# Stacking queries and keys for cross-attention with one transfer for both channel halves

## What was changed

One transfer takes one part of both channel halves into one slot: on the partition side it reads the two halves of a partition as one run, and head 2h+c becomes half c of head pair h (the columns of the weights are permuted on the host to fit). Per batch 12 transfers take the place of 24; all are issued by SyncE, in another order. GpSimd splits the queries before the second key half.

```diff
-        STACKED = 6 * CC * 16
+        STACKED = 6 * 16
...
-                def spread(dst, part, slots, parts, c, done):
-                    n = part.shape[3]
+                def spread(dst, part, slots, parts, done):
+
+                    n = CC * part.shape[3]
                     for slot in slots:
                         row = 16 * slot
-                        heads8 = dst[row:row + 16, r, 8 * c * n:8 * (c + 1) * n].rearrange("p (h n) -> p h n", h=8)
-                        sp.dma_start(heads8, part[:, parts, c]).then_inc(done, 16)
+                        heads = dst[row:row + 16, r, 0:8 * n].rearrange("p (h n) -> p h n", h=8)
+                        sp.dma_start(heads, part[:, parts].rearrange("p c n -> p (c n)")).then_inc(done, 16)
 
                 until(st_summed, 12 * (b - 2))
                 until(s_summed, 8 * (b - 2))
-                until(k_high, CC * b + 1)
-                spread(k_st, k_part, (0, 2, 5), 0, 0, k_stacked)
-                until(k_mid, CC * b + 1)
-                spread(k_st, k_part, (1, 4), 1, 0, k_stacked)
-                until(k_low, CC * b + 1)
-                spread(k_st, k_part, (3,), 2, 0, k_stacked)
                 until(q_high, b + 1)
-                for c in range(CC):
-                    spread(q_st, q_part, (0, 1, 3), 0, c, q_stacked)
+                spread(q_st, q_part, (0, 1, 3), 0, q_stacked)
+                until(k_high, CC * (b + 1))
+                spread(k_st, k_part, (0, 2, 5), 0, k_stacked)
                 until(q_mid, b + 1)
-                for c in range(CC):
-                    spread(q_st, q_part, (2, 4), 1, c, q_stacked)
+                spread(q_st, q_part, (2, 4), 1, q_stacked)
                 until(q_low, b + 1)
-                for c in range(CC):
-                    spread(q_st, q_part, (5,), 2, c, q_stacked)
+                spread(q_st, q_part, (5,), 2, q_stacked)
                 until(k_mid, CC * (b + 1))
-                spread(k_st, k_part, (1, 4), 1, 1, k_stacked)
+                spread(k_st, k_part, (1, 4), 1, k_stacked)
                 until(k_low, CC * (b + 1))
-                spread(k_st, k_part, (3,), 2, 1, k_stacked)
+                spread(k_st, k_part, (3,), 2, k_stacked)
...
                 if more_than(b, 1):
+                    split_q(b + 1)
                     split_k(b + 1, 1)
-                    split_q(b + 1)
...
-            def stack_second(b, r):
-
-                after(act, st_summed, 12 * (b - 2))
-                after(act, s_summed, 8 * (b - 2))
-                act.wait_ge(k_high, CC * (b + 1))
-                for slot in (0, 2, 5):
-                    half = k_st[16 * slot:16 * slot + 16, r, 8 * S:16 * S].rearrange("p (h n) -> p h n", h=8)
-                    act.dma_start(half, k_part[:, 0, 1]).then_inc(k_stacked, 16)
...
-                    if t == 0 and more_than(b, 1):
-                        stack_second(b + 1, (b + 1) % 3)
```

More of the change, by code:

```diff
@@ L1306, in _ @@
                 if b == 0:
-                    stack_second(0, 0)
                     for c in range(3):
@@ L1986, in by_channel @@
     def by_channel(v):
-        return v.reshape(*v.shape[:-1], CC, NH // CC, 16).swapaxes(-1, -2).reshape(v.shape)
+        return np.moveaxis(v.reshape(*v.shape[:-1], NH // CC, CC, 16), -3, -1).reshape(v.shape)
     def halves(v):
```

## The program it belongs to

```python
def _L0_xattn_ref(query, key_value, Wq, bq, Wk, bk, Wv, bv, Wo, bo):
    NUM_HEADS = 16
    D = Cq // H                      # 16 channels per head
    q = (query @ Wq + bq).reshape(B, Nq, H, D).transpose(0, 2, 1, 3)
    k = (key_value @ Wk + bk).reshape(B, Nkv, H, D).transpose(0, 2, 1, 3)
    v = (key_value @ Wv + bv).reshape(B, Nkv, H, D).transpose(0, 2, 1, 3)
    attn = jnp.einsum('bhqd,bhkd->bhqk', q, k) * scale
    attn = jnp.clip(attn, -CLAMP, CLAMP)
    attn = jax.nn.softmax(attn, axis=-1)
    x = jnp.einsum('bhqk,bhkd->bqhd', attn, v).reshape(B, Nq, Cq)
    return x @ Wo + bo

x = x + _L0_xattn_ref(_layernorm(x, axis=-1), ctx_768, ...)
```

## The kernel as it stood

| | us |
|---|---|
| median of 3 runs (lowest, highest) | 1589.32 (1586.36, 1596.78) |
| the profiled execution | 1587.71, span 1585.9 |
| TensorE matmul busy | 1348.2 (85%) |
| VectorE busy | 988.1 (62%) |
| GpSimd busy | 799.7 (50%) |
| ScalarE busy | 579.4 (37%) |

### Its profile

One profiled execution on the slowest core, in us unless ns is written; L12 is line 12 of the kernel. 1 busy time (PEld: TensorE's weight loads), 2 busy tenths in 40 slices (PEclk: granted clock), 3 DMA queues, 4 the chain that ended last, 5 costly groups with the idle time before them and its releaser, 6 DMA issues. The chain is left out here.

```text
span 1585.9 us, 31778 instructions
## 1 busy us (share of the span) xinstructions
PE 1348.2 (85%) x9914; PEld 906.4 (57%) x9915; DVE 988.1 (62%) x2297; ACT 579.4 (37%) x1420; POOL 799.7 (50%) x1138
## 2 busy tenths in 40 slices
PE   4788777778855899898999999999984899999996
PEld 2455555545533566666666666666652466666664
DVE  2687987897750678787877877788874122222221
ACT  1333333323311455454545545555542122212221
POOL 3234633553344557676766777777764122222222
PEclk9999999999965899999989999999996899999999
DMA  4994000000004555555555555555541223223222
GB/s 150 283 286 127 1 1 1 0 0 1 1 0 71 87 99 115 110 118 108 118 108 112 121 117 114 95 114 122 122 105 40 41 48 46 43 44 46 46 44 23
DMA packets 180331, 128.03 MB, mean 81 GB/s; under 512 B 69010, under 2 KB 173090, under 8 KB 180194
## 3 DMA queue, kind: packets, MB, share of 16 engines
q1 hardware_dynamic: 154066, 103.35, 28.3%
q0 software_dynamic: 12304, 14.10, 6.0%
q10 hardware_dynamic: 13824, 8.88, 3.4%
HBM read 36.10 MB, written 44.83 MB: 51 GB/s over the span
## 5 line engine op out<-in xcount | busy, mean ns | idle before, releaser
L1372 DVE TENSOR_REDUCE neg_raw<-bank_s 100x2 f32<-100x722 f32 x256 | 230.3, 900 | 72.1 <-PE bank_s L1566 71.5
L1243 ACT ACTIVATE prob<-bank_st 120x400 f32<-120x400 f32 (+1 forms) x384 | 166.5, 513 | 187.7 <-PE bank_st L1585 187.7
L1907 POOL DMA_INDIRECT out<-result,target x57 | 88.2, 1547 | 267.0 <-DVE result L1881 263.9
L1383 DVE TENSOR_SCALAR bank_st<-bank_st 120x400 f32<-120x400 f32 (+1 forms) x384 | 196.4, 572 | 0.0
L751 PE MATMUL bank_l<-q_heads,k 128*100 128x192 f32 (+4 forms) x512 | 120.6, 375 | 65.4 <-DVE attn L565 52.2
L1892 DVE TENSOR_TENSOR hidden<-silu,ebank_v 128x512 f32<-128x512 f32 x57 | 39.2, 687 | 196.9 <-PE ebank_v L1816 196.9
L1566 PE MATMUL bank_s<-k_st,q_st 96*128 96x361 bf16 x512 | 128.3, 333 | 38.1 <-DMA k_st<-k_part 35.0
L751 PEld LDWEIGHTS bank_l<-q_heads,k 128*100 128x100 f32 x512 | 79.8, 174 | 114.3 <-DVE attn L565 43.4
L399 ACT ACTIVATE q_heads<-q 32x192 f32<-32x192 f32 (+3 forms) x168 | 62.1, 370 | 225.7 <-DVE q L524 220.1
L1089 POOL TENSOR_TENSOR neg_diag<-xident_b,neg_max 100x400 bf16<-100x400 bf16 x128 | 109.2, 853 | 40.8 <-DVE neg_max L1377 38.4
L1816 PE MATMUL ebank_g<-expert_w,rows_t 128*128 x228 | 110.0, 605 | 1.3 <-DVE rows_t L1872 0.8
(11 more groups left out here) (207 smaller groups left out, 2721.9 us busy)
## 6 DMA issues: line engine op xcount, KB each, us to landing
slot_rows<-empty SPq DMA_DIRECT2D x9, 2967.0 KB, 29.2
k_st<-k_part SPq DMA_DIRECT2D x288, 90.2 KB
q_st<-q_part SPq DMA_DIRECT2D x384, 25.0 KB
kv<-in_ctx_t SPq DMA_DIRECT2D x32, 270.8 KB
k_st<-k_part ACTq DMA_DIRECT2D x96, 90.2 KB
expert_w<-in_w SPq DMA_DIRECT2D x16, 512.0 KB, 3.9
rows<-slot_rows SPq DMA_DIRECT2D x57, 129.0 KB, 2.1
residual<-in_w SPq DMA_DIRECT2D x16, 256.0 KB, 4.2
```

The source lines that it names most:

```text
L1243: act.activation(prob[0:KEYS[c], t % 2, c], bank_st[c][0:KEYS[c], 0:4 * T], ACT.Exp).then_inc(exp_done, 1)
L1372: dve.tensor_reduce(neg_raw[:, h:h + 2], bank_s[0:T, :, 0:S], AX.X, ALU.max, negate=True).then_inc(max_done, 1)
L1383: dve.tensor_scalar(tile, tile, CLAMP, -CLAMP, ALU.min, ALU.max).then_inc(clipped, 1)
```

## Measured

Change in run time: +4.8%.

The change made the kernel slower: 1662.91 us median (1658.36 to 1665.17, 10 runs) against 1586.3 us (1574.99 to 1596.78, 10 runs) before, a ratio of 1.0481 with a 95% interval of 1.0451 to 1.051.

What follows compares the result with a forecast made beforehand. TensorE was taken to set the attention stage's pace, busy 598.02 of 650 us. From 1589.3, minus 34.5 for vanished key waits, plus 6 for returning short waits on maxima and exponentials: about 1561 us, between 1548 and 1576.

Steps and rivals of the forecast that it cites:

- 4 us in hand: Stacking in attention: last key transfer issued near 721 to 722, landing two microseconds later, 4 us before the next scores.
- The issue times: SyncE per batch: six query issues of 0.6 to 0.8 us and six key issues of about 0.6 us.
- the 34.5 us that the sum took off for vanishing waits: Attention stage: the score matmul's 29 waits for stacked keys should vanish, saving at most 34.5 us.
- a loop between scores and maxima: Attention: score matmul and maximum wait for each other's bank, taking back nearly all; about 1580 us, within 1% 0.12.

## Review

### Why the prediction was wrong

The prediction was 1561 us, between 1548 and 1576, with 0.85 for faster. The kernel became 4.8% slower.

**The main cause is the start of the key transfers.** Fusing the halves means that nothing of a batch's keys can be stacked until the second half exists, and the order puts the queries first, so all 12 transfers wait until the queries are ready. With the key transfers cut in halves again and the six of the first half issued ahead of the queries, the kernel took 1546.21 us, 0.9761 of the time before; with exactly the same 18 transfers of a batch, but none ahead of the queries, it took 1734.08 us. These two differ in nothing but when six key transfers are issued, and lie 188 us apart.

**How the late start becomes a wait.** In the kernel after, one batch moves six key transfers of 180.5 KB (of 1024 bytes) and six query transfers of 50.0 KB, 1383 KB in all. They start when the queries are ready (SyncE waited for the queries 30 times between 530 and 1250, 404.1 us in all) and must have arrived before the batch's first scores. In the traced batch, 14.9 us passed from the first issue at 694.26 to the scores at 709.16: the drain, the time in which the transferred data arrives, with the DMA engines full and long stretches at 103 to 109 GB/s. Then the scores ran, and the step of TensorE that begins with them also held the projection of the queries of the following batch; these were ready and issued only at 717.84, 8.7 us later, with the DMA engines all but idle meanwhile (share 0.04 from 711 to 717). 14.9 and 8.7 close a loop of 23.6 us; the mean batch took 24.0 us, against 21.7 before. Before, the six transfers of the first key half went out from 709.41 to 714.34, while the queries were still in work, and so filled that time: from 709 to 715 the DMA engines were busy 0.40 there and moved 94 GB/s. The gap itself grew as well: from a batch's first scores to the high part of the next queries it took 6.6 us before (707.68 to 714.30, at the full clock) and 8.6 us after (709.16 to 717.74, most of it at half the clock).

**The step that failed.** The prediction took a transfer to be done about two microseconds after its issue, counted only SyncE's issue times, and found 4 us in hand: "Beginning the first key half later costs nothing as long as this slack holds". The issue times were right (four groups of about 1.85 us). The landing was not: the scores waited until 709.16, 7.2 us after the last key issue had ended at 701.99. The slack was gone, and a wait of 2.55 us stood in its place. The prediction had no term for the drain at all. A sum over bytes gives one: 1383 KB at the 105 to 123 GB/s of this trace are 11.5 to 13.5 us. The rate itself was not among the rows of the kernel before, whose attention moved 112 GB/s with the engines busy 0.54. So the 34.5 us that the sum took off for vanishing waits came out as 42.2 us more of them.

**Where the 73 us sit.** The span grew by 73.3 us: 42.2 us are longer waits of TensorE for stacked keys (35.0 to 77.2), and 31.6 us are the same matmuls taking longer (1348.2 to 1379.8 busy). The second part goes with the first: after the wait of 2.55 us the granted clock stood at 0.50 from 711 to 717, that is 1.2 GHz, and four matmuls of the key projection took 2.62 us there that took 1.38 at 704.55 at the full clock. With the first key half early, 0.6 us of waits for stacked keys are left, and the busy time falls to 1338.4 us. The prediction had no term for the clock either.

**What was right.** The prediction said that the scores waited because SyncE issues one transfer after another, and that fewer issues would remove the wait. That fits the run with the queries fused, all issues on SyncE and only the keys cut in halves with the first one early: the wait fell from 35.0 to 0.6 us and the kernel ran 2.4% faster than before (1.7 to 3.1%). That run changed the query transfers, the order of the splits and the issuing engine together, so which of them removed the wait is not shown. The strongest objection the prediction gave, a loop between scores and maxima, wasn't what happened: the score matmul's waits for the maxima were 2.5 us before, 2.0 after, and 5.7 where the waits for the keys were gone.

**The rivals.** The length of the pieces, 1444 bytes in place of 722, is not the main cause: at the same late start the kernel with short pieces took 1734.08 us, the one with long ones 1662.91. Whether long pieces drain more slowly is not shown by it, since SyncE took 13.0 us to issue the 18 short transfers and the DMA engines were not full throughout. That the missing second queue is the main cause is refuted: with the high key part back on ScalarE's queue, fused, the kernel still took 1641.85 us, so that it gives back some 21 of 77 us. The Trainium skill (DMA: Bandwidth & Descriptors, section "Issuing engines are not separate DMA queues") says that transfers run on the same 16 DMA engines whichever engine issues them, and that several issuers save only issue time; this run agrees, with the engines equally full at mostly 100 to 150 GB/s and the same mean of 123 GB/s.

**What stays open** is why the drain has its long stretches near 105 GB/s. Renumbering the slots, so that neighbouring transfers go to other rows, gave 1651.44 us, not clearly apart from the kernel after. The Trainium skill (SBUF — State Buffer, section "Door 1: The DMA port swizzle") gives 104 GB/s, measured at 1 MiB, for transfers that reach partitions 0 to 15; each of these reaches 16 partitions. The long stretches at 103 to 109 GB/s agree with it, but the start of the burst does not (225 GB/s from 697.4 to 698.3, when the first key transfer moved). Two queues writing to different rows at once did not raise the rate clearly, and no run varied the number of destination rows.

### What to carry to other kernels

Before merging transfers, ask when the last input of the merged transfer exists: merging trades issue time for a later start, and pays only if the drain (bytes over the rate the trace shows in a backlog) still fits between that moment and the first use. Issue time and drain are two separate sums; a queue that looks empty at its issuer may have 7 us of data still on the way. Merge what becomes ready together (the queries here) and leave apart what is ready early (the first key half).

### What the runs showed of the hardware

- Full DMA engines did not mean high throughput: the share was 0.9 and more at 103 to 109 GB/s in this drain, while the loads behind it moved at 336 to 395 GB/s. The DMA view of the kernel after, from 709.3 to 718:

```profile
DMA  9999999940000000000000000000000000000000
GB/s 395 377 386 386 336 371 288 262 76 23 28 20 20 27 13 0 0 0 0 0 0 0 0 0 0 0 0 0 0 0 0 0 0 0 0 0 0 0 0 0
```

- After a wait of 2.55 us on TensorE, until 709.16, the granted clock read 0.50 from 711 to 717. Over the kernel the busy time of the same matmuls rose with the waits for stacked keys: 1338.4 us with 0.6 us of them, 1348.2 with 35.0, 1379.8 with 77.2 and 1406.7 us with 124.8. The mean granted clock from 530 to 1180 us was 0.98, 0.96, 0.92 (there to 1250) and 0.88.
- The same bytes of a batch, all sent after the queries, took 14.9 us from the first issue to the scores in 12 transfers and 16.7 us in 18. In the first case issuing took 7.7 us and the scores followed 7.2 us after the last issue; in the second, 13.0 and 3.7 us.
